# Products that nobody reads, issued by TensorE ahead of its waits, in a two-layer decoder kernel

## The chip, the cores and the metric

The kernel runs on the 8 NeuronCores of one Trainium2 chip. The cores form two dies of four, and they share no data while the kernel runs: each executes the same program on its own inputs. The metric is the device time of the slowest core, in microseconds (us).

## The reference, cut to what matters

The reference is a decoder of two layers after which a layer norm follows every part. `x` is (2, 512, 1024) and `ctx_4096` is (2, 1024, 1024).

```python
x = _layernorm(x + _L0_attn_ref(x, w_attn, w_proj, adapter_wte, gating))   # 32 heads of 32, rope, causal, 10 prefix keys
x = _layernorm(x + _L0_xattn_ref(x, ctx, ...))                             # fake-quantised x (512x1024) @ ctx (1024x1024)
x = _layernorm(x + _L0_ffn_ref(x, W_base, lora_A, lora_B, router_W, ...))  # dense 1024x1024 and routed low-rank parts
x = _layernorm(x + _L1_attn_ref(x, Wq, Wkv, Wo))                           # 32 query heads, one key/value head, alibi, causal
x = _layernorm(x + _L1_xattn_ref(x, ctx, Wq, bq, Wk, bk))                  # one head of 1024 over the context rows
x = _layernorm(x + _L1_ffn_ref(x, w_gate, w_up, w_down, ...))              # int8-like quantised gated MLP, 1024 -> 512 -> 1024
```

## The kernel before, in words

Four cores work on each of the two sequences. All four compute layer 0 for the whole sequence (4 tiles of 128 rows), since layer 1's keys need every row; from layer 1 on each core keeps one tile of 128 rows. Most products are made in three fp16 passes (high by high, high by low, low by high), so a float32 operand is first split: ScalarE (ACT) writes the high part, VectorE (DVE) or GpSimd (POOL) the low part. Each stage is a block in which the five engines run their own instruction streams, and wait for one another by semaphores alone. A block ends with a barrier of all engines.

- `stage_attention0`. Everything is ordered by slots `s` of 0 to 159. Head group `lg` (8 groups of 4 heads, 16 slots each) is projected in slots 16 lg to 16 lg + 15 (`project`, L289, 24 products of 128x384 for each of 4 row tiles), its q and k are turned in `turn_qk` (L316) and split by DVE (`qkt_lo`). 20 slots later its units (one head and one row tile each, 128 in all) go through `scores` (L330), bias and maximum on DVE (L524), exponential on ACT (L483, L484), low part on DVE (`exp_lo`), a DMA transpose on the SP queue (L224, `turned`), and 7 slots after its scores through `attend` (L264 to L266, 128x32 products). `turn_y` (L403) transposes a finished window, which ACT (L500) and DVE (L70) split. The last slots also hold `context_sums` (L380, 8 products of 128x512 in slots 132 and 136) and `project_out` (L391 to L393, 6 products of 128x512 in slots 140 to 146). The last `attend` is in slot 154, the last `turn_y` in slot 156; slots 157 to 159 were empty on TensorE.
- `stage_dense`. Output projection (`proj`), quantised product with the context (`quant`) and feed-forward (`ffn`) of the four tiles, in the order of `SEQ`. L857 are the products of `three_passes`, L900 the quantised ones, L869 the transposes in `turn`, L1099 the sums on DVE. Keys and values of layer 1 follow (L925).
- `stage_layer1`. Queries (L1324, in `product`), attention (`scores` L1350, `turn_probs` L1356, `attend` L1366, `project` L1380), then cross attention: transposes of the normed rows (L1401), queries XQ and keys XK (192 products each of 128x128 at L1333), one product with `bk` (again L1324), scores XSC (48 products of 128x512 at L1333), `turn_weights` (L1427), `weigh` (L1436), and the MLP: transposes of the quantised rows (L1453), gate and up (16 products of 128x512 at L1324), the quantised inner row turned (L1462), down (8 products of 128x512 at L1467), and the last norm.

TensorE executes its stream in order. What stands ahead of a wait is executed before the wait, and what follows cannot start before both are over.

Of the kernel before, what the change touches and what calls it, by code (L numbers as in the profile page):

```python
# [24 lines left out]
P = 128  # L25
# [3 lines left out]
TT = T // P  # L29
KT = C // P  # L30
HALF = 512
NH, HD = 32, 32
G = 4
# [11 lines left out]
def wait(eng, sem, value):  # L45

    if value > 0:
        eng.wait_ge(sem, value)

# [29 lines left out]
def stage_attention0(nc, m, d):  # L79
    with ExitStack() as ctx:  # L80
# [105 lines left out]

        COLS_AT = {NG * ROUND + 8: 0, NG * ROUND + 4: 1}
# [21 lines left out]
        with nc.Block() as block:  # L209
# [52 lines left out]
            def _(pe):  # L262
                def three(out, lh, ll, rh, rl, start, stop):
                    pe.matmul(out, lh, rh, start=start, stop=False)  # L264
                    pe.matmul(out, lh, rl, start=False, stop=False)  # L265
                    return pe.matmul(out, ll, rh, start=False, stop=stop)  # L266

                def project(lg, i, first, end):
# [13 lines left out]
                    for n in range(first, end):  # L282
                        k, p = n // 3, n % 3
                        if lg == 0 and i == 0 and p == 0 and k % WK == 0:
                            pe.wait_ge(w_first, k // WK + 1)
                            pe.wait_ge(xT_lo, k // WK + 1)
                        if lg == 0 and i and n == 0:
                            pe.wait_ge(xT_lo, 4 + i)
                        mm = pe.matmul(LIN[i % 2][:, 0:QKV], m.xT[:, i, k, int(p == 2), :],  # L289
                                       (w_l if p == 1 else w_h)[:, lg % 2, k, :], start=(n == 0), stop=(n == PRODUCTS - 1))  # L290
# [28 lines left out]
                def scores(u):  # L319
# [3 lines left out]
                    q = slice(tile_of(w) * P, (tile_of(w) + 1) * P)  # L323
                    if u % ROUND == 0:
                        pe.wait_ge(qkt_lo, 2 * (g + 1))
                    wait(pe, exp_lo, u - 2)
# [78 lines left out]
                for s in range(SLOTS):  # L405
                    j, at, lg = s % G, s % ROUND, lg_of(s)
                    if j % 2 == 0 and (u := unit(s, 0)) is not None:
                        scores(u)
                    if (u := unit(s, ATTEND)) is not None:
                        attend(u)  # L410
# [8 lines left out]
                    for part in qk_part(s):  # L419
                        if s == QK_AT[0]:  # L420
                            pe.wait_ge(const_in, 16 * 7)
                        turn_qk(*part)
                    if s in COLS_AT:
                        context_sums(COLS_AT[s])
                    if s in PROJ_AT:
                        project_out(PROJ_AT[s])
                    if (g := attending(s, PS_AT)) is not None:
                        prefix_scores(g)
                    if (g := attending(s, PT_AT)) is not None:
                        turn_prefix_probs(g)  # L430

# [328 lines left out]
def stage_dense(nc, m, d):  # L760
    with ExitStack() as ctx:
# [62 lines left out]
        with nc.Block() as block:  # L824
# [27 lines left out]
            def _(pe):  # L852
                def three_passes(n, h, lhs, rhs_h, rhs_l, last, first=0):
# [18 lines left out]
                for n, (layer, t) in enumerate(SEQ):  # L872
# [20 lines left out]
                    for h in range(2):  # L893
                        wait(pe, evac, 2 * (n - 2) + h + 1)
# [15 lines left out]
                    if n in END:  # L910
                        turn(END[n])
# [255 lines left out]
def stage_layer1(nc, m, d, out):  # L1167
    with ExitStack() as ctx:
# [115 lines left out]
        with nc.Block() as block:  # L1284
# [35 lines left out]
            def _(pe):  # L1320
                def product(out, lhs, rhs):
# [21 lines left out]
                def scores(u):  # L1343
                    if u == 0:
                        pe.wait_ge(kvq_lo, 2)
# [50 lines left out]

                for h in range(2):
# [5 lines left out]

                pe.wait_ge(t_done, 2)
                for bank, at in zip(XQ, XQ_AT):
# [3 lines left out]
                    mm.then_inc(xq_ready, 1)  # L1409
                pe.wait_ge(xq_done, 3)  # L1410
# [6 lines left out]
                product(CB[:, 0:1], lambda k: xq[:, k, :], lambda k: bk[:, k:k + 1]).then_inc(xc_ready, 1)  # L1417
                pe.wait_ge(xk_done, 2)
# [22 lines left out]
                pe.wait_ge(xc_done, 1)  # L1441
                weigh(0, 0)
# [6 lines left out]
                pe.wait_ge(ident_done, 1)  # L1449
# [6 lines left out]
                for z in range(2):  # L1456
                    pe.wait_ge(qT_done, z + 1)
                    product(GU[z][:, :], lambda k: qT[:, z, k * P:(k + 1) * P], lambda k: w_io[:, k, z * I:(z + 1) * I])\
                        .then_inc(gu_ready, 1)
                pe.wait_ge(qi_done, 1)  # L1460
# [444 lines left out]
```

## Time and profile before

| what | value |
|---|---|
| median of 3 runs | 626.0 us (624.51 to 629.41) |
| the profiled execution, whole | 625.28 us |
| its span on the slowest core (core 5) | 623.5 us |
| spans of cores 0 to 7 | 616.9, 606.6, 613.9, 621.0, 611.9, 623.5, 615.7, 619.0 us |
| mean granted TensorE clock, cores 0 to 7 | 0.932, 0.935, 0.929, 0.924, 0.932, 0.927, 0.934, 0.919 |
| busy on core 5 | TensorE (PE) 83%, DVE 72%, ACT 54%, POOL 45% |

The profile is of one execution. A span runs from a core's first to its last instruction; 1.8 us of the execution lie outside the slowest one. The granted clock is a share of TensorE's full 2.4 GHz; 0.50 is 1.2 GHz. The end of a product is modelled, so a product counts as busy for some time after the next one has started.

### The profile page before, as it was taken

To read this page: it belongs to the slowest core of one execution; us is meant where nothing else is said; L and a number is where in the kernel's file an instruction comes from. 1 tells how busy PE (TensorE), PEld (TensorE's weight loads), DVE (VectorE), ACT (ScalarE), POOL (GpSimd) and SP (SyncE) were. 2 spreads that over 40 slices of the span, in tenths; PEclk is the share of its full clock that TensorE was granted. 3 is DMA by queue.
4 is the path that set the end of the run, shared out by engine and by line. 5 is a ranking of instruction groups with operands and counts; after the bars stand their busy time and mean duration, and the time that the engine had idled before them with its cause. 6 is when DMAs were issued, how large, how long until landed. Compare 5 with 4: busy or idle time off the path is not lost. (4 is left out here: it accounts for less than half of the span.)

```text
span 623.5 us, 12999 instructions; the slowest of 8 cores (606.6 to 623.5 us)
## 1 busy us (share of the span) xinstructions
PE 517.6 (83%) x4748; PEld 311.5 (50%) x4748; DVE 449.2 (72%) x1082; ACT 336.0 (54%) x790; POOL 280.3 (45%) x340
## 2 busy tenths in 40 slices
PE   3867899999989899979787689999996997888642
PEld 1333555555545455634433345554694675885320
DVE  2545888888888888765647787878555986775565
ACT  3435878787878786755416332112335994666110
POOL 0266867676767673210017762213334880215200
PEclk9896999999999999976889799999998999689967
DMA  8745997989787945785435323000079941558300
GB/s 215 226 133 149 158 184 171 158 168 182 155 169 169 146 87 85 99 205 101 73 124 186 112 108 169 1 2 2 0 263 317 245 192 54 219 203 187 84 1 34
DMA packets 101552, 86.29 MB, mean 138 GB/s; under 512 B 90096, under 2 KB 91504, under 8 KB 99952
## 3 DMA queue, kind: packets, MB, share of 16 engines
q1 hardware_dynamic: 99024, 72.60, 48.3%
q0 software_dynamic: 2464, 12.85, 7.9%
q8 instruction: 38, 0.62, 0.5%
q14 instruction: 26, 0.21, 0.2%
HBM read 66.29 MB, written 0.52 MB: 107 GB/s over the span
## 5 line engine op out<-in xcount | busy, mean ns | idle before, releaser
L289 PE MATMUL bank<-a_w_h,xT 128*128 128x384 f16 x512 | 150.4, 340 | 16.9 <-DVE a_w_l L70 10.3
L483 ACT ACTIVATE a_probs<-bank,a_nmax 128x512 f16<-128x512 f32 (+3 forms) x128 | 68.0, 531 | 58.8 <-DVE a_nmax L524 53.5
L289 PE MATMUL bank<-a_w_l,xT 128*128 128x384 f16 x256 | 87.2, 341 | 0.0
L524 DVE CUSTOM_DVE_ANT_0 bank<-bank,a_bias 128x512 f32<-128x512 f32 (+3 forms) x128 | 60.5, 510 | 36.9 <-PE bank L330 26.6
L289 PEld LDWEIGHTS bank<-a_w_h,xT 128*128 128x128 f16 x512 | 51.7, 101 | 51.9 <-DVE a_w_l L70 12.5
L484 ACT ACTIVATE bank<-bank,a_nmax 128x512 f32<-128x512 f32 (+3 forms) x128 | 64.7, 505 | 0.0
L70 DVE SCALAR_TENSOR_TENSOR a_probs<-bank,a_probs 128x512 f16<-128x512 f32 (+3 forms) x128 | 60.8, 480 | 3.3 <-ACT bank L484 3.2
L668 POOL TENSOR_TENSOR a_t<-a_qk,a_cos 128x256 f32<-128x256 f32 x32 | 24.4, 761 | 74.8 <-ACT a_qk L448 54.2
L264 PE MATMUL bank<-a_v_h,a_probsT 128*128 128x32 f16 x320 | 38.2, 181 | 4.3 <-DMA a_probsT<-a_probs 2.3
L650 POOL TENSOR_TENSOR a_w_l<-x,a_w_h 128x768 f16<-128x768 f32 x24 | 40.0, 1668 | 2.0
L264 PEld LDWEIGHTS bank<-a_v_h,a_probsT 128*128 128x128 f16 x320 | 27.3, 97 | 25.2 <-issue 15.1
L857 PE MATMUL bank<-de_w_h,xT 128*128 128x512 f16 x128 | 39.4, 379 | 0.0
L265 PE MATMUL bank<-a_v_l,a_probsT 128*128 128x32 f16 x320 | 36.9, 177 | 0.0
L266 PE MATMUL bank<-a_v_h,a_probsT 128*128 128x32 f16 x320 | 36.9, 177 | 0.0
L753 POOL TENSOR_TENSOR de_rstd<-de_ve,de_half 128x1 f32<-128x1 f32 x12 | 6.6, 550 | 67.3 <-DVE de_ve L734 67.3
L857 PE MATMUL bank<-s,yT_h 128*128 128x512 f16 x100 | 32.0, 404 | 5.6 <-DVE de_sums L1099 3.3
L672 POOL TENSOR_TENSOR a_t<-a_qk,a_sin 128x128 f32<-128x128 f32 x64 | 31.1, 505 | 0.0
L442 ACT ACTIVATE a_w_h<-x 128x768 f16<-128x768 f32 x32 | 27.0, 848 | 7.4 <-DMA x<-in_w_attn 7.4
L289 PEld LDWEIGHTS bank<-a_w_l,xT 128*128 128x128 f16 x256 | 25.7, 100 | 10.5 <-issue 2.2
L330 PE MATMUL bank<-a_qkT_h 32*128 32x512 f16 (+3 forms) x128 | 20.2, 312 | 11.5 <-DVE a_qkT_l L70 7.6
L648 POOL TENSOR_SCALAR x<-x 128x768 f32<-128x768 f32 x24 | 25.1, 1046 | 7.1 <-ACT a_w_h L442 7.0
L265 PEld LDWEIGHTS bank<-a_v_l,a_probsT 128*128 128x128 f16 x320 | 27.3, 97 | 1.7 <-issue 0.6
(315 smaller groups left out, 1495.0 us busy)
## 6 DMA issues: line engine op xcount, KB each, us to landing
x<-in_w_attn POOLq DMA_DIRECT2D x24, 384.0 KB, 4.4
de_p_st<-in_w_base SPq DMA_DIRECT2D x8, 512.0 KB, 4.1
s<-in_w_q SPq DMA_DIRECT2D x1, 4096.0 KB, 14.7
l_s<-in_w_xq SPq DMA_DIRECT2D x4, 1024.0 KB, 9.2
l_s<-in_w_o SPq DMA_DIRECT2D x1, 4096.0 KB, 16.9
s<-in_w_xk SPq DMA_DIRECT2D x1, 4096.0 KB, 27.4
l_s<-in_ctxT SPq DMA_DIRECT2D x1, 4096.0 KB, 13.6
x<-in_w_attn SPq DMA_DIRECT2D x8, 384.0 KB, 10.8
```

The source lines that it names most:

```text
L70: return eng.scalar_tensor_tensor(out=out, in0=src, scalar=scale, in1=hi, op0=ALU.mult, op1=ALU.subtract)
L264: pe.matmul(out, lh, rh, start=start, stop=False)
L265: pe.matmul(out, lh, rl, start=False, stop=False)
L266: return pe.matmul(out, ll, rh, start=False, stop=stop)
L289: mm = pe.matmul(LIN[i % 2][:, 0:QKV], m.xT[:, i, k, int(p == 2), :], (w_l if p == 1 else w_h)[:, lg % 2, k, :], start=(n == 0), stop=(n = ...
L442: act.activation(w_h[:, lg % 2, at, :], w_st[:, at, :], ACT.Copy, scale=WS).then_inc(w_hi, 1)
L483: act.activation(probs[:, u % RING, 0:n], SC[u % 4][:, 0:n], ACT.Exp, bias=shift, scale=-1.0).then_inc(exp_hi, 1)
L484: act.activation(SC[u % 4][:, 0:n], SC[u % 4][:, 0:n], ACT.Exp, bias=shift, scale=-1.0, accum_out=tot[:, w % (2 * TT), 0, u % G:u % G + 1] ...
L524: dve.tensor_tensor_reduce(SC[u % 4][:, 0:n], SC[u % 4][:, 0:n], bias[:, T - n:T], -1.0, BIG, ALU.add, ALU.min, nmax[:, u % RING:u % RING ...
L650: pool.tensor_tensor(w_l[:, lg % 2, at, :], w_st[:, at, :], w_h[:, lg % 2, at, :], ALU.subtract).then_inc(w_lo, 1)
L672: pool.tensor_tensor(o2[:, :, :, z * h:(z + 1) * h], src[:, :, :, (1 - z) * h:(2 - z) * h], sn, ALU.mult).then_inc(rope_part, 1)
L857: mm = pe.matmul(bank(n, h)[:, :], lhs(k, int(z == 2)), (rhs_l if z == 1 else rhs_h)[:, k, halves(h)], start=(i == 0), stop=(last and i == ...
```

## The change

A helper issues `count` products of 128x512 into a PSUM bank whose content is not needed at that place; no instruction reads what they write. Calls of it stand in all three stages. In `scores` of a group's first unit two waits change places; in the last slots waits for `exp_lo`, `z_sum` and `col_done` are new; in layer 1 the wait for `ident_done` moves to the start. The operands are the transposed input (`m.xT`) in the first stage, the quantised context (`m.qb`) in the second, and an identity matrix (`ident_b`) in the third.

```diff
+def idle_products(pe, out, lhs, rhs, count):
+    for _ in range(count):
+        pe.matmul(out, lhs, rhs, start=True, stop=True)
...
+        IDLE_AT = (NG * ROUND + 7, NG * ROUND + 9, NG * ROUND + 10, NG * ROUND + 11)
...
+                def idle(bank, count):
+                    idle_products(pe, bank[:, :], m.xT[:, 0, 0, 0, :], m.xT[:, 0, 0:2, :, :].rearrange("p k z t -> p (k z t)"), count)
...
                         if lg == 0 and i == 0 and p == 0 and k % WK == 0:
+                            if k:
+                                idle(SC[0], 3)
                             pe.wait_ge(w_first, k // WK + 1)
                             pe.wait_ge(xT_lo, k // WK + 1)
                         if lg == 0 and i and n == 0:
+                            idle(SC[0], 5)
                             pe.wait_ge(xT_lo, 4 + i)
...
+                    wait(pe, exp_lo, u - 2)
                     if u % ROUND == 0:
+                        idle(SC[u % G], 3)
                         pe.wait_ge(qkt_lo, 2 * (g + 1))
-                    wait(pe, exp_lo, u - 2)
...
+                    if s >= START + UNITS:
+                        pe.wait_ge(exp_lo, UNITS - G + 1)
+                        idle(SC[0], 4)
                     if (u := unit(s, ATTEND)) is not None:
                         attend(u)
...
                         if s == QK_AT[0]:
+                            idle(SC[0], 14)
                             pe.wait_ge(const_in, 16 * 7)
                         turn_qk(*part)
                     if s in COLS_AT:
                         context_sums(COLS_AT[s])
+                    if NG * ROUND <= s < NG * ROUND + G:
+                        pe.wait_ge(z_sum, NG)
+                        idle(LIN[0], 4)
+                    if s in IDLE_AT:
+                        pe.wait_ge(col_done, 1)
+                        idle(LIN[1], 4)
                     if s in PROJ_AT:
                         project_out(PROJ_AT[s])
...
+                idle(SC[0], 6)
... stage_dense
                     for h in range(2):
+                        if layer == "proj" and t == TT - 1 and h == 0:
+                            idle(EXT, 8)
                         wait(pe, evac, 2 * (n - 2) + h + 1)
...
                     if n in END:
+                        if layer == "proj" and n > 1:
+                            idle(EXT, 4)
                         turn(END[n])
... stage_layer1
                     if u == 0:
+                        pe.wait_ge(ident_done, 1)
+                        idle(OB[0], 7)
                         pe.wait_ge(kvq_lo, 2)
...
+                idle(TR[1], 12)
                 for h in range(2):
                     pe.wait_ge(ln.normed, h + 1)
...
+                idle(XQ[0], 3)
                 pe.wait_ge(t_done, 2)
...
+                idle(XK[0], 9)
                 pe.wait_ge(xq_done, 3)
...
+                idle(XSC[0], 4)
                 pe.wait_ge(xk_done, 2)
...
                 pe.wait_ge(xc_done, 1)
+                idle(XV[0][0], 4)
                 weigh(0, 0)
...
-                pe.wait_ge(ident_done, 1)
+                idle(TR[0], 36)
                 for z in range(2):
                     pe.wait_ge(q_done[z], 1)
...
+                idle(TRI, 14)
                 pe.wait_ge(qi_done, 1)
```

By the calls, 148 such products are added in the first stage (9, 15, 14, 24, 16, 16, 48 and 6 in the order of the slots, the 24 being 3 in each of 8 groups), 16 in the second and 89 in the third.

## Rows read from the trace of the kernel before

**Rows 1.** The page, granted clock in 40 equal slices of the span

```profile
PEclk9896999999999999976889799999998999689967
```

**Rows 2.** Busy time by engine in stretches: PE, PEld, DVE, ACT, POOL, clock

```profile
180.00:195.00 15.00, 14.84 (x168) 8.68 (x170) 12.99 (x43) 12.85 (x36) 9.71 (x13) 1.00 0.73 129
...
280.20:287.10 6.90, 6.33 (x40) 3.09 (x40) 5.17 (x18) 5.29 (x17) 0.00 (x0) 0.51 0.72 140
...
529.40:539.70 10.30, 7.75 (x63) 7.35 (x64) 7.44 (x9) 7.27 (x9) 0.50 (x1) 0.50 0.83 358
...
549.90:553.30 3.40, 3.40 (x36) 3.40 (x34) 3.35 (x4) 2.60 (x4) 0.00 (x0) 0.50 1.08 463
...
590.90:604.50 13.60, 5.92 (x26) 3.12 (x27) 9.12 (x12) 3.55 (x3) 2.07 (x1) 0.50 0.01 1
```

**Rows 3.** Timeline of PE, scores of the first and second group

```profile
52.74 0.61 PE L330 MATMUL bank<-a_qkT_h 32*128 32x512 f16 x2
...
84.58 0.39 PE L330 MATMUL bank<-a_qkT_h 32*128 32x512 f16 x2 [1.16 <-DVE a_qkT_l L70]
```

**Rows 4.** Timeline of PE, then of ACT, slots 130 to 136

```profile
267.74 0.28 PE L330 MATMUL bank<-a_qkT_h 32*128 32x256 f16 x2 [0.99 <-DVE a_probs L70]
...
269.16 0.66 PE L316 MATMUL bank<-ident,a_r 128*128 128x128 f32 x4 [0.74 <-POOL a_r L676]
...
271.42 0.61 PE L330 MATMUL bank<-a_qkT_h 32*128 32x512 f16 x2 [1.39 <-DVE a_qkT_l L70]
...
283.54 3.59 PE L380 MATMUL bank<-qb,ones 128*128 128x512 bf16 x8 [0.24 <-DVE a_apT_l L70]
...
276.84 0.69 ACT L483 ACTIVATE a_probs<-bank,a_nmax 128x512 f16<-128x512 f32 x1 [4.74 <-DMA a_probsT<-a_probs]
```

**Rows 5.** End of stage 1: PE's busy time, and the timeline of all engines

```profile
304.50:313.50 9.00, 4.31 (x70) 2.85 (x69) 4.59 (x18) 2.05 (x8) 0.00 (x0) 0.67 0.32 46
...
312.34 0.47 PE L403 MATMUL bank<-ident,a_y 128*128 128x128 f32 x1 [1.20 <-DVE a_y L540]
...
313.16 0.29 DVE L70 SCALAR_TENSOR_TENSOR yT_l<-bank,yT_h 128x128 f16<-128x128 f32 x1 [0.88 <-ACT yT_h L500]
...
315.15 0.59 PE L857 MATMUL bank<-s,yT_h 128*128 128x512 f16 x1 [2.34 <-PEq L65]
```

**Rows 6.** Waits of PE and of DVE for others, 315 to 371 us

```profile
PE bank L869 <- DVE de_rows L742: 5.6, 1, 5.6
...
DVE de_sums L1099 <- PE bank L857: 3.8, 2, 3.2
```

**Rows 7.** Timeline of PE, layer 1 up to the cross attention's scores

```profile
473.19 0.59 PE L1350 MATMUL bank<-l_kS,l_qS 96*128 96x512 f16 x2 [3.52 <-DMA l_qS<-l_qT_h]
...
530.54 1.97 PE L1401 MATMUL bank<-ident,l_rows 128*128 128x128 f32 x8 [3.63 <-DVE l_rows L742]
...
533.92 0.82 PE L1333 MATMUL bank<-xoT,xT 128*128 128x128 f16 x6 [1.42 <-DVE xoT L70]
...
549.43 0.51 PE L1333 MATMUL bank<-xT,l_s 128*128 128x128 f16 x6 [1.90 <-DVE xT L1626]
...
561.79 1.90 PE L1324 MATMUL bank<-l_bk,xT 128*128 128x1 f32 x16
...
564.84 4.05 PE L1333 MATMUL bank<-l_s,xT 128*128 128x512 f16 x18
```

**Rows 8.** Waits of DVE for others, 541 to 550 us

```profile
DVE xT L1621 <- PE bank L1333: 1.8, 3, 0.8
```

**Rows 9.** Timeline of PE, the MLP

```profile
597.84 1.01 PE L1453 MATMUL bank<-l_ident_b,l_bias 128*128 128x128 bf16 x8 [10.66 <-DVE l_bias L1703]
...
600.42 5.64 PE L1324 MATMUL bank<-s,l_bias 128*128 128x512 bf16 x16
...
610.48 0.40 PE L1462 MATMUL bank<-l_ident_b,l_qi 128*128 128x128 bf16 x4 [4.42 <-DVE l_qi L1734]
...
611.40 3.54 PE L1467 MATMUL bank<-s,l_qiT 128*128 128x512 bf16 x8 [0.52 <-DVE l_qiT L1685]
```

More of the change, by code:

```diff
@@ L852, in _, with idle @@
             def _(pe):
+                def idle(bank, count):
+                    idle_products(pe, bank[:, :], m.qb[:, 0, 0:P], m.qb[:, 0, 0:HALF], count)
                 def three_passes(n, h, lhs, rhs_h, rhs_l, last, first=0):
@@ L1320, in _, with idle @@
             def _(pe):
+                def idle(bank, count):
+                    idle_products(pe, bank[:, :], ident_b[:, :], ident_b[:, :].unsqueeze(1).broadcast_to([P, HALF // P, P]), count)
                 def product(out, lhs, rhs):
```

## Prediction, made before the change was run

> **What bounds the kernel now.** I read the page first. Its row of slices has the granted clock at 9 or full in most slices, and low ones at the start, in the middle and at the end [rows 1]. Then the busy time by stretch: in the steady rounds of the first attention TensorE is busy 14.84 of 15 us at full clock, so it is the bound there and has nothing to regain; at half clock (1.2 of 2.4 GHz) it is busy 6.3 of 6.9 us around slot 136, 7.8 of 10.3 us ahead of the cross attention's queries, and 5.9 of 13.6 us in the MLP [rows 2]. Slower products matter only where TensorE is what the others wait for. So I went through the timelines stage by stage: how long TensorE waits at each place of a call, on whom, and what follows at half clock. The core's mean clock of 0.927 means some 91 us at half clock (0.146 of 623.5), but much of that is idle or beside DVE, ACT and DMA work.
>
> **The price of an added product.** At full clock 18 products of 128x512 take 4.05 us [rows 7], 0.22 us each; at half clock 8 take 3.59 us [rows 4], 0.44 us each. In order as the stream is, a call costs nothing only where count times price is below the wait behind it. 253 products at 0.22 us are 56 us of TensorE's time; the question is how much of that lies outside waits.
>
> **Stage 1, slots 0 to 127.** In the first 45 us the loads and the splits set the pace, and the 38 products there, 8.4 us, fall into several waits for them. I take nothing, gain or loss, with -1 to +1 as bounds. At slot 20 there is no wait: `scores` starts without idle time at half clock [rows 3], so 3 products cost 3 x 0.44 = 1.3 us at most; DVE and ACT have slack later in that round, so I take +0.6. In the other rounds the wait for `qkt_lo` is 1.16 us [rows 3], alike in most groups; 3 x 0.22 = 0.66 us fit. The swapped waits change nothing, as DVE makes that `exp_lo` before `qkt_lo`. Nothing is queued behind but TensorE's own scores. 0.
>
> **Slots 128 to 146.** The calls of slots 128 to 132 are 19 products, 4.2 us, against waits of 0.99 + 0.74 + 1.39 = 3.1 us [rows 4]; what is late by 1.1 us there has cover, since ACT waits for a transposing DMA until 276.84 [rows 4], 4.74 us, behind the loads of x. The new waits for `z_sum` and `col_done` are over by then. The 16 products of slots 135 to 139 are 3.5 us at full clock against about 1.4 us of waits, +2.1; if the clock is up they give back half of the 3.59 us of `context_sums` [rows 4], -1.8, and about 1.4 us of the first `project_out`. Net -1.1. If the clock is low there after all (TensorE waits for that DMA either way), they cost 7 us less 1.4, and only `project_out` gains: +3. I take 0, with -1.1 to +3.
>
> **Slots 147 to 159 are where I expect the bill.** The call at `s >= START + UNITS` stands in 12 slots, and 6 products more follow: 54 products, 11.9 us. From the last `project_out` at 304.5 to the last work of any engine at 313.45 (L70 on DVE, 313.16 + 0.29) there are 9.0 us, of which TensorE is busy 4.31 (an upper bound, as ends are modelled) [rows 5], so 4.7 us are free. 11.9 - 4.7 = 7.2 us would be the upper bound. The lower: 18 products (slots 157 to 159 and the last call) follow the last `turn_y`, whose end lies 0.64 us ahead of DVE's: 4.0 - 0.6 = 3.3 us with no cover at all, since the block's barrier waits for them. Between them: the 63 small products and 3 transposes need less than 4.31 us without the waits between and with the clock full, about 2.3 by their starts; 304.5 + 11.9 + 2.3 is 318.7, against 313.45. +5.0, with 3.3 to 7.2. Everything of the next stage starts later by that, its loads too.
>
> **Stage 2.** It starts at full clock now, which shortens its first products, but DVE waits for TensorE only at the very start (3.8 us in two waits) and never again before 371 us, while TensorE waits 5.6 us for DVE's L742 at once [rows 6]. DVE, with ACT and the loads, sets the pace, and the 16 products lie in such waits. 0, with -1.3 (the core whose loads come soonest) to 0. From 375 us on nothing is changed.
>
> **Layer 1, attention.** 7 products, 1.5 us, in a wait of 3.52 us for a DMA [rows 7]. The first units then run at full clock; DVE and ACT alternate with TensorE there, so of some 3.4 us of half clock I take -0.7 (0 to -1.5).
>
> **Cross attention.** 12 products, 2.6 us, in a wait of 3.63 us [rows 7]. The 8 transposes take 1.97 us at half clock [rows 7] and are on the path, -0.6; the queries start at 533.92 [rows 7] and run at half clock until 539.7 [rows 2]; a half of these 5.8 us would be 2.9. But the keys start when DVE has split the queries, and DVE waited for TensorE only 1.8 us there, three times [rows 8]; I let 1.3 of that go, since its own steps come after. -1.9 in all. The keys began after a wait of 1.90 us [rows 7] and ran at half clock for 3.4 us [rows 2]: -1.3 with the 9 products (2.0 us) in that wait. 4 products ahead of XSC have no wait behind them, since TensorE goes from L1324 (561.79, 1.90 us [rows 7]) to XSC at once: +0.9. Sum -2.3, bounds -2.9 and +0.3 (clock not held). The Trainium skill says in "TensorE: Matmul & The Clock Gate", Part 4, that transposes do not count as TensorE activity the way products do. No row here isolates that; by it the clock would be down again for the queries, and my sum would be about 1.5 us higher.
>
> **MLP.** 36 products, 7.9 us, in a wait of 10.66 us; 2.7 us of it stay empty, and then come transposes. Ahead of the keys a wait of 1.90 us was followed by half clock [rows 2, 7], so the clock may fall here too. If it holds, the 16 products of 5.64 us take 3.6, and -2.0 reaches the end over DVE [rows 9]. The 14 products are 3.1 us in 4.42, and `DOWN` of 3.54 us for 8 gives -0.9 for its first half, the second being behind DVE [rows 9]. I take -0.9 and a third of 2.0, -1.6; bounds -2.9 and -0.9.
>
> **Sum.** +0.6 + 0 + 5.0 + 0 - 0.7 - 2.3 - 1.6 = +1.0 us on the profiled execution of 625.3, so 626.3. The median is 0.7 above that execution, so 627.0. Another core may be the slowest; the tail's cost falls on all alike, since each had the same empty slots.
>
> **Rivals.** (1) *Slower: the filler does not hold the clock, because it ends before the waits do and the clock falls in what is left.* The gains of layer 1 (4.6 us) go, and the costs stay: 0.6 + 1.5 + 5.0 + 0.9 = +8.0, 634.0. For it: 2.7 us left empty in the MLP, the transposes ahead of the queries. Against: waits of 1.16 us in this core's rounds were followed by full clock. It decides when more than half of the 4.6 us fails and slot 135 costs as well. Chance 0.19. (2) *Faster: the clock stays full at every place with a call, and the tail costs its lower bound.* -1.1 + 3.3 - 1.0 - 1.5 - 2.9 - 2.9 = -6.1, 619.9; with the cooler cores gaining too, a little less. For it: all cores have the same low stretches, and the slowest has the more of them. Chance 0.18. (3) *More activity brings down the clock where it is now full.* Each tenth of it lost over the 205 us of steady rounds (60 to 265) would add 23 us. Against: 14.84 of 15 us busy at 1.00 [rows 2]. Chance 0.02. The Trainium skill has this in "TensorE: Matmul & The Clock Gate", Part 1, as a peak-current limit of 13/16 of the clock once three cores of a die run dense products; by its figure the rounds would be 47 us longer, an estimate from that page. This trace shows no such level.
>
> **How the numbers follow.** Forecast 627.0, chance 0.61, its own range 621.5 to 632 from the bounds (tail -1.7/+2.2, slots 135 to 139 -1.1/+3, layer 1 -2.5/+3, not all at one end). Less than 1% (6.3 us) is about what a measurement of this kernel cannot tell from no change. With the rivals the range is 618.5 to 634.5. Faster by over 1% (below 619.7): about a half of rival 2 and a small part of the forecast's lower tail, 0.15. Slower by over 1% (above 632.3): rivals 1 and 3 for the most part, 0.21. Within 1%: 0.64.
>
> **What would show it.** From the last `project_out` to the next stage's first product: 10.6 us before (304.5 to 315.15 [rows 5]), 15 to 17 after, with 54 added products in it, TensorE last into the barrier. In the rounds the waits ahead of `scores` shrink by 0.66 us and the rounds keep their length. Stage 2 keeps its length. Queries and keys begin earlier after L1401; L1324 of the MLP shows 3.6 us if the clock held and 5.6 if not; `DOWN` 1.9. The prediction is wrong if the tail's products find cover, if slots 135 to 139 run at half clock and delay the projection by more than 3 us, or if DVE turns out to have waited on TensorE in stage 2.

## The result, and the profile after

The changed kernel took 633.4 us (median of 10 runs) against 626.1 us for the kernel before on the same chip. The ratio is 1.0105, 95% interval 1.0072 to 1.0138: slower by about 6.6 us, and the interval reaches to both sides of the 1% that the forecast took as its limit. Ratios and means over executions leave out those, of both kernels, in which cores of one die ran at a lower clock (in one execution of the kernel before, all four of a die at a mean of 0.78). The predicted 627.0 us was 1.0014 of before; the range of 618.5 to 634.5 holds the result, but it came out near its upper end, and two stages, the first 60 us and the cross attention, cost more than the prediction has.

The page of the changed kernel (its slowest core, 2; profiled execution 635.35 us, span 632.7). The first row is the busy time of each engine, the second the granted clock in 40 slices, the third the added products of stage 1: count, busy us, mean ns, and the idle time ahead of them.

```profile
PE 560.4 (89%) x4994; PEld 329.6 (52%) x5001; DVE 450.4 (71%) x1082; ACT 335.1 (53%) x790; POOL 280.6 (44%) x340
...
PEclk9897999999899999999999799999997999988886
...
L53 PE MATMUL bank<-xT 128*128 128x512 f16 x148 | 39.2, 397 | 6.0 <-DVE a_v_l L75 5.6
```

So the change does what it says: the clock slices that were low at the start and in the middle [rows 1] are at 7 to 9, and the mean clock of the eight cores is 0.951 to 0.985 where it was 0.919 to 0.935. On core 5 TensorE is busy 548.6 us instead of 517.6, 6% more, and the kernel is slower. (The last five slices of core 2 are a matter by themselves, below.)

Since loads reach the cores at different times, I compare stages by their mean over the eight cores: each column is the distance between the first products of two stages in the timeline of TensorE, in us, from the one profiled execution of each kernel. "First 60" ends at the first `scores`, "rounds" at the first `project_out`, "tail" runs from the last `project_out` to stage 2's first product; "cross" from the transposes of L1401 (L1438 after) to the first `weigh`, "MLP" from there to the end without the 11 us of weighing.

```
stage                          before   after   difference
first 60                        49.53   51.93   +2.4
rounds (to first project_out)  239.39  238.10   -1.3
first to last project_out       13.15   12.03   -1.1
tail                            11.13   16.43   +5.3
stage 2, to layer 1's queries  136.16  134.90   -1.3
layer 1, attention              75.01   74.97    0.0
cross attention                 44.41   45.49   +1.1
weighing                        10.96   11.55   +0.6
MLP to the end                  36.31   34.96   -1.4
all, mean of the core spans    616.05  620.36   +4.3
```

The timeline of TensorE at the end of stage 1, core 5 of the changed kernel. L416 is `turn_y` (L403 before), L884 the next stage's first product, as in [rows 5]:

```profile
302.82 1.03 PE L53 MATMUL bank<-xT 128*128 128x512 f16 x4
...
309.57 1.89 PE L53 MATMUL bank<-xT 128*128 128x512 f16 x8
311.30 0.27 PE L416 MATMUL bank<-ident,a_y 128*128 128x128 f32 x1
311.40 4.05 PE L53 MATMUL bank<-xT 128*128 128x512 f16 x18
317.13 0.59 PE L884 MATMUL bank<-s,yT_h 128*128 128x512 f16 x2 [1.67 <-PEq L70]
...
311.92 0.29 DVE L75 SCALAR_TENSOR_TENSOR yT_l<-bank,yT_h 128x128 f16<-128x128 f32 x1 [1.04 <-ACT yT_h L524]
```

After the last `turn_y` 18 added products follow one another until 315.4, and DVE's last work was over at 312.2: TensorE comes last into the barrier.

The rounds, [rows 3] again: the 3 products stand in the wait, which is 0.52 us instead of 1.16.

```profile
78.47 0.81 PE L53 MATMUL bank<-xT 128*128 128x512 f16 x3
79.81 0.39 PE L343 MATMUL bank<-a_qkT_h 32*128 32x512 f16 x2 [0.52 <-DVE a_qkT_l L75]
```

The cross attention of the same core, which answers to [rows 7]. L1367 (L1333 before) does the queries (`xoT`), then the keys (`xT,s`), then the scores over 512 columns (XSC).

```profile
526.49 1.11 PE L1438 MATMUL bank<-ident,l_rows 128*128 128x128 f32 x8 [1.03 <-DVE l_rows L766]
...
529.15 0.51 PE L1367 MATMUL bank<-xoT,xT 128*128 128x128 f16 x6 [0.91 <-DVE xoT L75]
...
539.88 2.10 PE L53 MATMUL bank<-l_ident_b 128*128 128x512 bf16 x9
544.54 0.51 PE L1367 MATMUL bank<-xT,l_s 128*128 128x128 f16 x6 [2.56 <-DVE xT L1668]
...
555.27 1.90 PE L1358 MATMUL bank<-l_bk,xT 128*128 128x1 f32 x16
557.03 1.02 PE L53 MATMUL bank<-l_ident_b 128*128 128x512 bf16 x4
557.89 1.46 PE L1367 MATMUL bank<-s,xT 128*128 128x512 f16 x6
```

The transposes take 1.11 us instead of 1.97 and the queries 10.89 us instead of 13.61, all at the higher level of the clock. But the keys begin only 0.8 us sooner after the transposes did, 18.05 us instead of 18.89, and that is what the transposes themselves gave up. The kernel before shows it too. On its core 1 the transposes were at the higher level, and the queries mostly at the lower one (13.69 us); the keys began 18.06 us after the transposes all the same:

```profile
516.32 1.11 PE L1401 MATMUL bank<-ident,l_rows 128*128 128x128 f32 x8 [3.63 <-DVE l_rows L742]
...
534.38 0.51 PE L1333 MATMUL bank<-xT,l_s 128*128 128x128 f16 x6 [1.71 <-DVE xT L1626]
```

From the end of the transposes to the keys it is 16.9 us (16.91 to 16.98) on every core of all fourteen profiles, whether the queries took 10.89 us or 13.7. The 2.7 us that the queries gave up stand in front of the keys as a longer wait: 9 products and then 2.56 us of nothing.

DVE in the same stretch: its timeline, and its waits for others from 528 to 545 us.

```profile
532.08 4.77 DVE L75 SCALAR_TENSOR_TENSOR s<-s 128x1024 f16<-128x1024 f32 x4 [0.41 <-ACT s L1521]
536.76 0.68 DVE L1663 SCALAR_TENSOR_TENSOR xT<-bank,l_bq 128x512 f32<-128x512 f32 x1
538.55 2.21 DVE L1668 TENSOR_TENSOR xT<-xT 128x512 f16<-128x512 f32 x1 [1.10 <-ACT xT L1561]
...
541.82 2.67 DVE L1668 TENSOR_TENSOR xT<-xT 128x384 f16<-128x384 f32 x2 [0.39 <-ACT xT L1561]
```

```profile
DVE xT L1668 <- ACT xT L1561: 1.5, 2, 1.1
DVE xoT L75 <- ACT xoT L1548: 0.9, 1, 0.9
DVE s L75 <- ACT s L1521: 0.4, 1, 0.4
DVE l_s L75 <- ACT l_s L1521: 0.2, 1, 0.2
```

TensorE isn't among those DVE waits for. DVE splits weight rows (L75) until 536.8, then goes back and forth with ACT over the queries until 544.5, and that is when the keys begin. So the 1.8 us of [rows 8], which DVE waited for TensorE before, were no slack at all for the start of the keys: a faster clock in the queries gave nothing there, and only the transposes' 0.8 us came through.

What the empty 2.56 us do is seen on another core of the same execution. Core 3, the keys, where 18 products at the higher level take 1.17 us:

```profile
540.93 0.51 PE L1367 MATMUL bank<-xT,l_s 128*128 128x128 f16 x6 [2.56 <-DVE xT L1668]
541.28 1.28 PE L1367 MATMUL bank<-xT,s 128*128 128x128 f16 x18
542.35 0.85 PE L1367 MATMUL bank<-xT,l_s 128*128 128x128 f16 x6
542.99 2.13 PE L1367 MATMUL bank<-xT,s 128*128 128x128 f16 x18
544.91 0.84 PE L1367 MATMUL bank<-xT,l_s 128*128 128x128 f16 x6
```

The clock falls within the first products after the wait and is back some 3 us later; on cores 3, 4, 6 and 7 the keys take 12.52 us, on 0, 1 and 5 10.89. (Core 2 has 11.96 for another reason, the level of 0.8125 described at the end.) Before, three cores had 12.52 and five 10.89. The change did not take the dip away, although on core 5 itself it happened to: 10.89 us instead of 12.52.

The MLP of core 5, against [rows 9]:

```profile
581.32 7.93 PE L53 MATMUL bank<-l_ident_b 128*128 128x512 bf16 x36
592.05 1.03 PE L1494 MATMUL bank<-l_ident_b,l_bias 128*128 128x128 bf16 x8 [2.80 <-DVE l_bias L1745]
...
594.73 5.35 PE L1358 MATMUL bank<-s,l_bias 128*128 128x512 bf16 x16
599.91 3.19 PE L53 MATMUL bank<-l_ident_b 128*128 128x512 bf16 x14
604.78 0.40 PE L1504 MATMUL bank<-l_ident_b,l_qi 128*128 128x128 bf16 x4 [1.68 <-DVE l_qi L1776]
605.70 1.90 PE L1509 MATMUL bank<-s,l_qiT 128*128 128x512 bf16 x8 [0.52 <-DVE l_qiT L1727]
```

The clock was down for the transposes and for most of the 16 products (5.35 us, before 5.64), and up for `DOWN` (1.90, before 3.54).

The first 34 us of the same core. L301 is the first projection (L289 before), L328 a `turn_qk`.

```profile
23.16 1.24 PE L53 MATMUL bank<-xT 128*128 128x512 f16 x5 [0.86 <-DVE a_v_l L75]
...
27.16 3.19 PE L53 MATMUL bank<-xT 128*128 128x512 f16 x14
30.18 0.60 PE L328 MATMUL bank<-ident,a_r 128*128 128x128 f32 x4
...
32.19 1.25 PE L53 MATMUL bank<-xT 128*128 128x512 f16 x5 [0.44 <-DVE a_qkT_l L75]
```

Here the bracket stands in the wrong place for a filler. The products at 23.16 and 32.19 have their idle time *ahead* of them and none behind: `project` first waits for `v_lo` or `qkt_lo` (the branch ahead of its loop), then issues the 5 products, and the wait they were meant to fill (`xT_lo`) is over by then. The 14 at 27.16 run on into L328 without a gap; before, TensorE waited 1.41 to 2.34 us there on four cores and 0.26 us or less on the other four, while 14 products take 3.1.

### The profile page after: what moved, and what is told of

It is laid out like the page before. It is cut to its first block and busy times, and to the rows that moved or that the text cites. A ratio compares the mean times of both kernels' runs of the same rounds, so it can differ in the third digit from the quotient of the medians.

```text
span 632.7 us, 13489 instructions; the slowest of 8 cores (612.6 to 632.7 us)
## 1 busy us (share of the span) xinstructions
PE 560.4 (89%) x4994; PEld 329.6 (52%) x5001; DVE 450.4 (71%) x1082; ACT 335.1 (53%) x790; POOL 280.6 (44%) x340
## 5 line engine op out<-in xcount | busy, mean ns | idle before, releaser
L301 PE MATMUL bank<-a_w_h,xT 128*128 128x384 f16 x512 | 146.5, 332 | 9.5 <-DVE a_w_l L75 7.3
L301 PE MATMUL bank<-a_w_l,xT 128*128 128x384 f16 x256 | 84.9, 332 | 0.0
L301 PEld LDWEIGHTS bank<-a_w_h,xT 128*128 128x128 f16 x512 | 50.8, 99 | 40.4 <-DVE a_w_l L75 7.6
L75 DVE SCALAR_TENSOR_TENSOR a_probs<-bank,a_probs 128x512 f16<-128x512 f32 (+3 forms) x128 | 60.9, 481 | 3.4 <-ACT bank L508 3.2
L53 PE MATMUL bank<-xT 128*128 128x512 f16 x148 | 39.2, 397 | 6.0 <-DVE a_v_l L75 5.6
L884 PE MATMUL bank<-de_w_h,xT 128*128 128x512 f16 x128 | 39.4, 379 | 0.0
L884 PE MATMUL bank<-s,yT_h 128*128 128x512 f16 x100 | 29.7, 379 | 2.1 <-PEq L70 1.7
L301 PEld LDWEIGHTS bank<-a_w_l,xT 128*128 128x128 f16 x256 | 25.2, 99 | 10.4 <-issue 1.2
## 6 DMA issues: line engine op xcount, KB each, us to landing
s<-in_w_q SPq DMA_DIRECT2D x1, 4096.0 KB, 12.2
```

Of the source, the lines that this page charges most:

```text
L53: pe.matmul(out, lhs, rhs, start=True, stop=True)
L75: return eng.scalar_tensor_tensor(out=out, in0=src, scalar=scale, in1=hi, op0=ALU.mult, op1=ALU.subtract)
L884: mm = pe.matmul(bank(n, h)[:, :], lhs(k, int(z == 2)), (rhs_l if z == 1 else rhs_h)[:, k, halves(h)], start=(i == 0), stop=(last and i == ...
```

## The experiments

Twelve kernels, each against the kernel before on its own chip. Beside ratios, the table has the mean of the eight core spans over the executions, with its standard error; it moves less than the slowest core does. The kernels that are the kernel before with some calls (e2, e6 and e8) have the two swapped waits of `scores` and the earlier wait for `ident_done` as well.

```
kernel               median us  ratio, 95% interval       mean core span
before                  626.1   1                         617.5 +- 0.2
changed kernel          633.4   1.0105 [1.0072, 1.0138]   620.8 +- 0.6
e1_no_tail              627.7   1.0028 [0.9993, 1.0063]   616.0 +- 0.4
e2_tail_alone           632.2   1.0128 [1.0098, 1.0158]   622.7 +- 1.1
e3_layer1_alone         625.3   1.0002 [0.9966, 1.0038]   617.7 +- 0.3
e4_no_start             629.5   1.0087 [1.0049, 1.0124]   618.5 +- 0.5
e5_best                 619.4   0.9903 [0.9871, 0.9935]   610.4 +- 0.5
e6_start_alone          631.8   1.0068 [1.0029, 1.0108]   619.2 +- 0.4
e7_layer1_retuned       624.2   0.9962 [0.9923, 1.0000]   614.5 +- 0.6
e8_middle_alone         623.3   0.9966 [0.9937, 0.9994]   614.9 +- 0.5
e9_start_in_waits       619.8   0.9895 [0.9830, 0.9960]   610.9 +- 0.6
e10_start_on_path       620.8   0.9925 [0.9874, 0.9977]   612.3 +- 0.6
e11_mlp_retuned         617.7   0.9884 [0.9826, 0.9943]   609.1 +- 0.9
e12_tail_one            618.9   0.9895 [0.9835, 0.9956]   610.5 +- 0.4
```

**The tail.** e1 is the changed kernel without these calls; e2 has them and no others.

```
-                    if s >= START + UNITS:
-                        pe.wait_ge(exp_lo, UNITS - G + 1)
-                        idle(SC[0], 4)
...
-                idle(SC[0], 6)
```

> All calls but those of slots 148 to 159 and the last one of 6 products (54 products out). Theory T (the tail's products are the bill): from the last project_out to stage 2's first product 11 us again instead of 16.4, the span 5.3 us shorter than with the whole change on every core, and the time against the kernel before between -2 and +2 us. Rival S (the bill is in the first 50 us, or in a lower clock at the end): the tail's 5 us are given back by the start of stage 2, whose first products and loads would be no sooner, and the time stays 4 us or more above the kernel before.

> The kernel before with only those 54 products. Theory T: the stretch from the last project_out to stage 2 grows from 11.1 to 16.4 us and the time by about 5 us (ratio 1.008), stage 2 not shorter by more than 1 us though it starts at full clock. Rival S: full clock at the start of stage 2 gives 3 us or more back, so ratio 1.003 or less.

Without them the tail lasts 9.95 us on the mean of the cores, with them alone 16.43, in both kernels to 0.1 us. Alone they cost 5.3 us of the tail and 5.2 of the mean core span, and the ratio is 1.0128 where 1.008 was expected. Between e1 and the whole change the tail differs by 16.43 - 9.95 = 6.5 us, the mean core span by 4.8. That a tail with nothing in it lasts 9.95 us in e1 and 11.13 before is open: e6, which has no call from slot 21 to the tail, has 9.9 us as well, and e3 and e7, which have none in stage 1, 10.8.

**Layer 1.** e3 keeps the calls of layer 1 alone (7, 12, 3, 9, 4, 4, 36 and 14 products).

> The kernel before with only the 89 products of layer 1. Theory D (DVE's splitting of the queries sets when the keys start): transposes to keys 18.1 us on every core whatever the clock, keys 10.9 or 12.5 us by whether the clock fell in the emptier wait ahead of them, 0.9 us lost ahead of the scores; MLP 2 us shorter; together -1 to -2 us against before. Rival F (a full clock shortens the whole cross attention): transposes to weigh under 42 us, in all -5 us. Rival P (the added products bring down the clock at the end): stretches at 0.81 of the clock on some cores, the time above the kernel before.

Ratio 1.0002, so the 1 to 2 us of the expectation are not there. What the MLP gains, 35.10 us instead of 36.31, the cross attention gives back in part, 45.01 instead of 44.41, and the rest, 0.6 us, is within the scatter of the other stages. The keys began 18.06 us after the transposes, on every core.

**The first 60 us.** e4 is the changed kernel without the 41 products there, e6 the kernel before with them alone.

```
-                            if k:
-                                idle(SC[0], 3)
...
-                            idle(SC[0], 5)
...
-                            idle(SC[0], 14)
...
-                        idle(SC[u % G], 3)
+                        if u:
+                            idle(SC[u % G], 3)
```

> The whole change without the 41 products of the first 60 us (9, 14, 15 and the 3 of slot 20). If they delay the first scores by the 2.4 us that the mean of the profiles shows, the time is 2 us below the whole change and the first scores come at 49.5 us in the mean of the cores. If that difference is the loads' own scatter (44.9 to 53.0 us within one execution), the time is that of the whole change within 1 us.

> The kernel before with the added products of the first 60 us alone (3 and 5 in the first projection, 14 ahead of the first turn of q and k, 3 ahead of slot 20's scores). Theory A (these calls are partly on the path): the mean of the core spans 2 us above before, with the first scores 1 to 3 us later on most cores, ratio about 1.003. Theory B (the loads set this stretch, as the prediction took it, and the difference seen lies in the spread between chips): the first scores at the same time within 0.6 us on the mean of the cores, ratio 1.000 to 1.001.

The mean core span falls by 2.3 us without them (620.8 to 618.5) and rises by 1.7 with them alone. The first scores come at 51.45 us in e6, 49.53 before.

**Which calls of the first 60 us?** e9 and e10 split them, on e5 (below) as the base. e9 has the 3 products ahead of each piece of k and the 5 of i = 1. e10, whose edit against e5 is shown, has the rest; neither has the 3 of slot 20.

```
                         if lg == 0 and i and n == 0:
+                            if i >= 2:
+                                idle(SC[0], 5)
                             pe.wait_ge(xT_lo, 4 + i)
...
                         if s == QK_AT[0]:
+                            idle(SC[0], 14)
                             pe.wait_ge(const_in, 16 * 7)
```

> e5_best with those calls of the first projection put back that end in a wait of their own on every core before: the 3 products ahead of each next piece of k, and the 5 of i = 1. Theory A (only products that follow another wait cost, since that wait already took the whole slack): same as e5_best within 1 us on the mean of the core spans, the first scores no later than 0.6 us. Theory B (any product in the first 20 us costs, since the loads' order of arrival differs by core): 1.5 us or more later.

> e5_best with the other calls of the first projection put back: the 5 products of i = 2 and of i = 3, which the program issues after the branch that has just waited for v_lo or qkt_lo, and the 14 ahead of the first turn of q and k. Theory A: i = 3's five cost 1.1 us, i = 2's five 1.1 to 2.3, the fourteen 3.1 less the 1.4 to 2.3 us that TensorE waited there: 3 to 5 us later at the first scores, and 2.5 to 4 us on the mean of the core spans over e5_best. Theory B (DVE's and the loads' work behind it has slack): less than 1 us.

The first scores: e5 48.79 us, e9 48.29, e10 51.64. The 14 products of e9 show no cost. The 24 of e10 cost 2.9 us there, just below the 3 to 5 expected; but the start differs by several us from core to core (44.6 to 52.3 in e5), so this difference of two means has a standard error of 1.5. On the mean core span e10 is 1.9 us above e5 (standard error 0.8), less than the 2.5 to 4 expected. All profiles together are a firmer ground: up to the first `project_out` the four with these calls need 290.8 us on average and the ten without 288.8, a difference of 1.9 with a standard error of 0.4. The timeline of core 5 in e9 for comparison with the last fence above; here the waits are empty, and the projection follows them at once:

```profile
26.36 0.48 PE L302 MATMUL bank<-a_w_h,xT 128*128 128x384 f16 x1 [3.68 <-issue]
31.30 0.63 PE L329 MATMUL bank<-ident,a_r 128*128 128x128 f32 x4 [0.31 <-issue]
33.34 0.34 PE L302 MATMUL bank<-a_w_h,xT 128*128 128x384 f16 x1 [0.44 <-DVE a_qkT_l L75]
```

**The middle.** e8 has the calls of the rounds, of slots 128 to 139 and of stage 2 alone.

> The calls of the rounds (3 ahead of each round's first scores but slot 20's), of slots 128 to 139 and of stage 2 alone. Theory A (slots 128 to 139 hold the clock for project_out): first to last project_out 12.0 us on every core instead of 12.0 to 13.9, the way on to the next stage 10.0 instead of 11.1, nothing elsewhere: 2 us less than before, ratio 0.997. Theory B (stage 1 ends by ACT and its transposing DMA, and the next stage's loads take back what TensorE gains): the first DVE step of stage 2 starts no earlier, ratio 1.000.

First to last `project_out` 12.03 us on every core, the tail 9.95: both as expected, ratio 0.9966. The first of the two is due to these calls (13.3 us in e6, which lacks them); the tail is not shown to be, since e6 has the same.

**Lengths.** e5 is the changed kernel without the tail's and the first 60 us' calls and with three other lengths; e7 has layer 1's calls alone with those lengths.

```
-                idle(XK[0], 9)
+                idle(XK[0], 20)
...
-                idle(XSC[0], 4)
...
-                idle(TR[0], 36)
+                idle(TR[0], 46)
```

> The changed kernel without its calls of the first 60 us, of slot 20 and of the tail (slots 147 to 159 and the last one), without the 4 products ahead of XSC, with 20 products ahead of the keys instead of 9 and 46 ahead of the MLP's transposes instead of 36. Theory A (the tail costs 5.3 us, the calls of the first 60 us 2.3, and the clock fell ahead of the keys and the MLP because the calls ended 2.6 us before the waits did): keys 10.89 us on every core instead of up to 12.52, cross attention from its first turn to the weighing 43.8 us on the mean of the cores instead of 45.5, L1358 of the MLP 3.6 us instead of about 5.6; mean of the core spans 611 to 613 us against 617.3 before, ratio about 0.992. Theory B (the lengths of the calls don't matter, since DVE sets the pace in layer 1): the keys become shorter and the wait behind them or the last DVE steps longer, the stretch stays 44.5 us or more, ratio about 0.998.

> The calls of layer 1 alone, with the three lengths of the first run of this call (20 ahead of the keys, none ahead of XSC, 46 ahead of the MLP's transposes). Theory A: keys at 10.89 us on every core, XSC 0.9 us earlier, the MLP's L1358 at 3.6 us; 2.5 us less than layer 1's calls as they are gave, ratio to before about 0.996. Theory B (DVE sets the pace): the keys' 1.6 us come back as a longer wait behind them; ratio 0.999 to 1.001.

Core 5 of e5:

```profile
534.82 4.48 PE L53 MATMUL bank<-l_ident_b 128*128 128x512 bf16 x20
539.49 0.51 PE L1360 MATMUL bank<-xT,l_s 128*128 128x128 f16 x6 [0.19 <-DVE xT L1660]
...
575.40 10.09 PE L53 MATMUL bank<-l_ident_b 128*128 128x512 bf16 x46
586.13 0.62 PE L1486 MATMUL bank<-l_ident_b,l_bias 128*128 128x128 bf16 x8 [0.64 <-DVE l_bias L1737]
...
588.43 3.62 PE L1351 MATMUL bank<-s,l_bias 128*128 128x512 bf16 x16
...
596.76 0.40 PE L1496 MATMUL bank<-l_ident_b,l_qi 128*128 128x128 bf16 x4 [1.69 <-DVE l_qi L1768]
597.67 3.49 PE L1501 MATMUL bank<-s,l_qiT 128*128 128x512 bf16 x8 [0.52 <-DVE l_qiT L1719]
```

With 0.19 us left empty instead of 2.56 the keys take 10.89 us on all eight cores, in e5 and in e7, and the cross attention 43.17 to 43.18 us on each of the sixteen. With 0.64 instead of 2.80 us the MLP's 16 products (L1351; L1358 after, L1324 before) take 3.62 instead of 5.35 on this core, and the way from the first transposes of `q` to those of `qi` is 10.6 us on six cores (12.2 to 12.8 before) and 11.9 to 12.3 on two. Layer 1's calls go from a ratio of 1.0002 to 0.9962 (their intervals overlap; the mean core span falls from 617.7 to 614.5, clear of its error), and the whole to 0.9903. More products and a shorter empty rest came together in every one of these runs, so they can't be told apart. The same profile shows a case that went the other way: the 14 products ahead of `qi` end 1.69 us before the wait does, as they did, and this time `L1501` is at the lower level (3.49 us), which in the changed kernel it was not after 1.68 us. Hence e11, with 21 products:

```
-                idle(TRI, 14)
+                idle(TRI, 21)
```

> e5_best with 21 products instead of 14 ahead of the transposes of qi, since its 14 end 1.69 us before the wait does and L1501 then takes 3.4 to 3.6 us. Theory A (an empty wait of 1.7 us lets the clock fall, one of a few tenths does not): L1501 takes 1.9 us on every core and the whole gains 0.8 us, the half ahead of DVE's first step. Theory B (DVE behind it sets the end): the kernel ends within 0.2 us of e5_best, measured from the transposes of qi.

Core 2 of e11:

```profile
600.34 4.70 PE L53 MATMUL bank<-l_ident_b 128*128 128x512 bf16 x21
605.21 0.40 PE L1496 MATMUL bank<-l_ident_b,l_qi 128*128 128x128 bf16 x4 [0.18 <-DVE l_qi L1768]
606.13 1.90 PE L1501 MATMUL bank<-s,l_qiT 128*128 128x512 bf16 x8 [0.52 <-DVE l_qiT L1719]
```

1.90 us on all eight cores. From the transposes of `qi` to the end it is 12.18 us instead of 12.64: 0.5 us, not the expected 0.8. In e5 the clock had fallen on five cores only: those gain 0.4 to 0.9 us, the other three nothing. The ratio, 0.9884, is the best of the study, but its interval doesn't set it apart from e5's.

**A tail that fits?** e12 has 1 product instead of 4 in each of the 12 slots, and no last call.

> e5_best with one product in each of slots 147 to 159 (12, 2.6 us) where the change had 4, and no last call. In the tail TensorE has 4.7 us free in e5_best. Theory A (total against total: a product costs nothing as long as the free time holds it): the way from the last project_out to the next stage stays at 9.9 us. Theory B (the tail is a chain that goes from TensorE to DVE and ACT and back in each slot, so each product delays what follows it): 1 to 2.6 us longer, at most 12.6 us.

The tail is 10.34 us instead of 9.93, between the two theories and nearer to the first: of 2.6 us of products (at the higher level) 2.2 found cover. The free time of the tail is real, and the 54 products overran it.

## Why the prediction was right or wrong

**The tail, +5.0: right.** +5.3 measured, alone. From the end of the last `project_out` (301.1) to L884 it was 16.0 us on core 5, with 54 products in it, where 15 to 17 were predicted; the added 18 behind the last `turn_y`, which made the lower bound, are the 4.05 us row.

**Rounds and slots 128 to 146.** The waits ahead of `scores` shrank by 0.64 us (0.66 predicted) and nothing was late. Slots 135 to 139 came out at their favourable end, where I had taken 0 between -1.1 and +3: the clock was up, the 8 products of `context_sums` took 1.89 us on core 5 instead of 3.59, and first to last `project_out` is 1.1 us shorter on the mean of the cores (1.4 on core 5, the figure of that term). Whether the products ahead of it cost what I put against it is lost in the scatter of the rounds. e8 shows the same 12.03 us without the rest of the change.

**The first 60 us, +0.6: wrong, +1.9 to +2.3.** The step that failed is "the 38 products there fall into several waits for them". I added up waits and products of a stretch instead of asking of each call which wait stands *behind* it. The branch of `project` waits for `v_lo` or `qkt_lo` first; what follows it is on the path. Two calls of 5 stood there, and the 14 were 3.1 us against waits of 0 to 2.34 behind them. e9 and e10 put the cost on these calls, within the errors given; the 3 of slot 20, for which I had taken the +0.6, were never tested by themselves.

**Stage 2, 0.** It became 1.3 us shorter, and 0.2 longer in e1, which has the same calls in it, so the stage scatters by more than its 16 products could show. No cost of theirs is seen.

**Attention of layer 1, -0.7: 0.0 measured.** The stage differs by several us from core to core (73.0 to 77.6 before), so -0.7 could not be told from nothing, and no run isolates it. That a wait for a DMA sets its beginning, and ACT with DVE what follows, is argued and not shown.

**Cross attention, -2.3: wrong, +0.3 to +0.6.** On the six cores of the profile that aren't at the third level of the clock (below) it is 44.84 us against 44.54 before for the same cores, in e3 +0.6. (Core 5, for which I had worked the sum out, has 44.02 instead of 45.69, -1.7, since its keys were among those that the clock spared; that is luck.) This is the largest miss, and three terms made it. Transposes and queries (-1.9) gave 0.0 to 0.8, by core, 0.6 on average, and all of it is the transposes' (-0.6 in the forecast). The step that failed is the other 1.3: the forecast saw that DVE's steps stand between the queries and the keys, took the 1.8 us of [rows 8] as a measure of the slack and let 1.3 of it go, where the keys start 16.9 us after the transposes' end on every core, whatever the clock of the queries. My doubt that the clock would be down again for the queries, because they follow transposes, which would have added 1.5 us, did not come true: with 3 products between, they took 10.89 us on all eight cores. The keys (-1.3) gave nothing on average, because the time that the queries saved went into the wait ahead of them: the 2.0 us of products filled a wait of 1.90 us, but it had become one of 4.50. The prediction kept the wait at 1.90 us, although of the 2.9 us that it saved in the queries 1.6 would by its own terms not move the keys and so had to lengthen the wait. XSC (+0.9) was right: the gap is 2.46 us instead of 1.60 on cores 0, 1 and 3 to 7.

**MLP, -1.6: -1.4 on all cores, -1.05 on the six.** `DOWN` was right: 1.9 us, and from the transposes of `qi` to the end about 1.0 us less. The held clock, to which I had given a third of 2.0 us, did not come: the 16 products took 5.35 us. Cores 2 and 3, at 0.8125 instead of the lower level, took 4.11 and 4.37 and bring the mean to -1.4. With 46 products and 0.64 us behind them instead of 36 and 2.80 the clock held on six of eight cores in e5.

**The whole.** By the terms, +1.0; the mean of the cores says +3.3 over all executions (+4.3 in the profiled one), and the misses of the first 60 us (+1.5), of the cross attention (+2.7) and of layer 1's attention (+0.7), less 1.1 at `project_out`, would make +4.8, so they account for it within the scatter of the stages. The slowest core, which is what is timed, says about 6: 630.1 us against 624.4 over the executions. Why the slowest core is 9.3 us above the mean rather than 6.9 stays open. It is as wide in e6, which has only the calls of the first 60 us, and in e4, which lacks them (9.4 and 9.1; e1 8.8, e2 8.0), but not in e3 (5.7), e5, e7 and e8 (7.0 each). The third level of the clock isn't the reason for the loss: without the two executions in which core 2 had a lower clock (0.951 and 0.928) the slowest core is still 629.2 us.

**The rivals.** The first (the filler doesn't hold the clock, 634.0) has the time nearly right, and part of the mechanism: ahead of the keys and the MLP the calls ended before the waits did. But the gains weren't all lost, and it priced the first 60 us at 0.6 as well. The second failed at the tail. The third, more activity bringing down a full clock, needs its own paragraph, with the hardware.

## What to carry to other kernels

Filler costs nothing only in front of the one wait that is going to be served last at that point of the program: issue it ahead of the first wait of a branch and not between two, and be sparing where a stage ends, as products behind the last real work have nothing to hide them (54 cost 5.3 us there, 12 cost 0.4). Its count has to be set against the wait as it is *after* the change, which every product that runs faster ahead of it makes longer; the runs held the clock each time where the filler ended within 0.2 us of it. And ask first whether the next step waits for TensorE at all: if another engine's chain sets it (16.9 us here on each core), only the products behind that point can gain.

## What the runs showed of the hardware

**A third level of the clock.** In the profiled execution of the changed kernel cores 2 and 3 ran at 0.8125 from about 560 us on, core 2 to 626, core 3 to 610; elsewhere the profiles have only 1 and 0.5. Busy time and granted clock of core 2 in that stretch, and its scores, where 18 products take 4.90 us instead of 4.05:

```profile
556.00:626.00 70.00, 63.49 (x409) 34.77 (x406) 43.30 (x66) 22.72 (x28) 13.15 (x9) 0.82 0.33 83
```

```profile
572.06 4.90 PE L1367 MATMUL bank<-l_s,xT 128*128 128x512 f16 x18
```

It makes this execution's slowest core some 3 to 5 us longer (scores 12.78 us instead of 10.52, weighing 13.3 instead of 11.0, and a part of the keys, less what the MLP gains as it is not at 0.5 there), and of the fourteen profiles it is the only one with this level. The other two cores of the die did not have it. The Trainium skill describes a level of 13/16 in "TensorE: Matmul & The Clock Gate", Part 1, as one that takes a whole die once three of its cores run dense products. The number agrees. Its condition alone did not bring the level on here: all eight cores are at their densest in the rounds, and have 0.99 or 1.00 of the clock there in e1, e5 and e11, which have the same products in the rounds. Core 5 of the changed kernel had this from 60 to 265 us:

```profile
60.00:265.00 205.00, 193.34 (x2209) 112.35 (x2208) 170.49 (x537) 154.63 (x452) 137.26 (x198) 0.99 0.80 147
```

So more activity did not lower the clock where it was full. The 0.78 that four cores of a die had in the kernel before (see the result) may be this level, though no profile shows it; if so, the added products are not needed for it. What brings the third level on is open.

**How much of a wait stayed empty went with what the clock did, and not alike on all cores.** With 0.18 or 0.19 us left empty the clock was up afterwards every time: for the keys on all 48 cores of e5, e7 and e9 to e12, and for `DOWN` on all eight of e11. With 2.56 us left ahead of the keys it fell to the lower level on four of eight cores of the changed kernel, and on 18 of 32 with e1, e3 and e4. In between both were seen, and for neither case have I a reason. `DOWN`, behind 14 products and 1.25 to 1.69 us of nothing, was at the lower level on 13 of 40 cores in e5, e7, e9, e10 and e12 (five of eight in e5), but on only one of 30 in the changed kernel, e1, e3 and e4. And with 0.64 us left ahead of the MLP's transposes and 1.22 us between their two groups it fell on 16 of 48 cores (two of eight in e5 and e11, four in e9 and e12). Nor is the length of the wait all there is to it: in e8, which has no calls in layer 1, waits of 1.8 to 3.0 us ahead of the keys were followed by 10.89 us on all eight cores. On core 3 above, the fall came after the keys had begun again, with 18 products at 2.13 us, and the clock was back 3 us later.
